# A four-layer graph network on one core: match-and-replace sort, squares on ScalarE, per-unit slot products, counts spread by TensorE, another order

**Profile.** One profiled execution on the slowest core, in us unless ns is written; L12 is line 12 of the kernel. 1 busy time (PEld: TensorE's weight loads), 2 busy tenths in 40 slices (PEclk: granted clock), 3 DMA queues, 4 the chain that ended last, 5 costly groups with the idle time before them and its releaser, 6 DMA issues.

```text
span 1529.1 us, 33204 instructions
## 1 busy us (share of the span) xinstructions
PE 1307.5 (86%) x10223; PEld 687.4 (45%) x10223; DVE 1394.1 (91%) x4066; ACT 1230.3 (80%) x1703; POOL 869.4 (57%) x1173
## 2 busy tenths in 40 slices
PE   3888888888888898988888988888888889888884
PEld 2544444444444444544444544444444445444442
DVE  7799999989999899998989999899898998989964
ACT  1598888888878888887888878888788977878994
POOL 1355665755556655556655656655566554666564
PEclk9999999999989999998999999999899998999997
DMA  2001000111000111000100000101000000000000
GB/s 55 18 26 29 12 22 26 29 29 28 12 19 25 28 28 28 4 28 25 28 28 28 4 24 28 28 28 28 4 24 28 28 28 4 24 28 28 18 12 14
DMA packets 78709, 35.59 MB, mean 23 GB/s; under 512 B 37392, under 2 KB 78352, under 8 KB 78608
## 3 DMA queue, kind: packets, MB, share of 16 engines
q1 hardware_dynamic: 78608, 34.59, 8.1%
HBM read 21.99 MB, written 12.58 MB: 23 GB/s over the span
## 4 chain that ended last, share of the span: by engine, by line
DVE 53%; PE 20%; issue 13%; ACT 8%; POOL 4%; DVEq 1%; ACTq 0%; POOLq 0%
DVE srt_w L1190 12%; DVE pair L1368 9%; DVE srt L1183 6%; PE ps_v L900 5%; PE ps_v L889 4%; DVE pair L1370 4%; POOL sq L514 3%; DVE ln_sum L1257 3%; PE ps_a L926 2%; ACT wbuf L678 2%; DVE perm L1252 2%; DVE h L1268 2%; ACT hbuf L673 2%; PE ps_a L936 2%; DVE xc L1259 2%
## 5 line engine op out<-in xcount | busy, mean ns | idle before, releaser
L668 ACT ACTIVATE sbuf<-ps_v,b1c 128x1024 f32<-128x1024 f32 x288 | 326.2, 1133 | 59.8 <-PE ps_v L889 59.8
L889 PE MATMUL ps_v<-ebuf,w1z 64*128 64x512 f32 x1152 | 366.3, 700 | 0.2
L900 PE MATMUL ps_v<-hbuf,w2bd 64*64 64x512 f32 x2304 | 338.8, 660 | 30.3 <-ACT wbuf L678 30.3
L673 ACT ACTIVATE hbuf<-sbuf 128x1024 f32<-128x1024 f32 x288 | 312.3, 1084 | 0.0
L678 ACT ACTIVATE wbuf<-ps_v 128x1024 f32<-128x1024 f32 x288 | 303.5, 1054 | 4.8 <-DVE pair L1368 3.2
L1368 DVE SCALAR_TENSOR_TENSOR pair<-wbuf,einv,pair 128x512 f32<-128x512 f32 x384 | 287.9, 750 | 3.9 <-ACT wbuf L678 3.4
L1190 DVE SCALAR_TENSOR_TENSOR srt_w<-srt_w,srt 128x128 f32<-128x128 f32 x640 | 282.1, 502 | 0.4
L514 POOL TENSOR_TENSOR sq<-xc 128x256 f32<-128x256 f32 x128 | 123.9, 968 | 148.4 <-DVE xc L1259 148.2
L518 POOL TENSOR_TENSOR var<-var,eps 128x4 f32<-128x4 f32 x128 | 51.0, 398 | 269.3 <-DVE var L1264 269.3
L879 PEld LDWEIGHTS ps_arg<-ranked,c16s 128*128 128x128 f16 x1792 | 86.7, 102 | 242.4 <-issue 170.1
L664 ACT ACTIVATE ebuf<-ps_arg 128x512 f32<-128x512 f32 x288 | 177.5, 616 | 6.3 <-PE ps_arg L879 6.3
(11 more groups left out here) (193 smaller groups left out, 2459.1 us busy)
## 6 DMA issues: line engine op xcount, KB each, us to landing
adj_t<-in_adj SPq DMA_DIRECT2D x32, 256.0 KB, 2.9
adj_c<-in_adj SPq DMA_DIRECT2D x32, 256.0 KB, 3.4
x_t<-in_x SPq DMA_DIRECT2D x32, 128.0 KB, 3.0
x_h<-x SPq DMA_DIRECT2D x32, 128.0 KB, 1.7
x_h<-h SPq DMA_DIRECT2D x32, 128.0 KB, 1.8
out<-ofin SPq DMA_DIRECT2D x32, 128.0 KB, 2.0
c32s<-in_table SPq DMA_DIRECT2D x1, 387.0 KB, 5.5
c16s<-in_table SPq DMA_DIRECT2D x1, 384.0 KB, 4.3
```

What stands on the lines that cost most here:

```text
L668: act.activation(sbuf1[q][:, :], ps_v1[:, :], ACT.Exp, bias=b1c[:, 0:1]).then_inc(s1_done, 1)
L673: act.activation(hbuf[q][:, :], sbuf1[q][:, :], ACT.Ln, bias=1.0).then_inc(h_done, 1)
L889: m = pe.matmul(ps_v1[:, 512 * i:512 * i + 512], w1z[k, i, :], e_of(u)[k, :], start=True, stop=True)
L900: m = pe.matmul(ps_v2[o, 512 * e:512 * e + 512], w2bd[k, k], hbuf[q][k, 512 * i:512 * i + 512], start=True, stop=True)
```

**Starting point.**

| | us |
|---|---|
| median of three runs | 1532.03 (1530.54 to 1534.24) |
| profiled execution, its own time | 1530.85 |
| its span | 1529.1 |
| VectorE (DVE) busy | 1394.1 (91%) |
| TensorE (PE) busy | 1307.5 (86%) |
| ScalarE (ACT) busy | 1230.3 (80%) |
| GpSimd (POOL) busy | 869.4 (57%) |
| chain that ended last | DVE 53%, PE 20%, issue 13%, ACT 8%, POOL 4% |

**Reference program.**

```python
def layer0(x, L, theta):            # Chebyshev, 4 orders
    z_prev = x; out = z_prev @ theta[0]; z_curr = L @ x; out = out + z_curr @ theta[1]
    for k in (2, 3):
        z_next = 2.0 * L @ z_curr - z_prev
        out = out + z_next @ theta[k]; z_prev, z_curr = z_curr, z_next
    return out
def layer1(x, A, W):                # normalised graph convolution
    A = A + eye; r = where(A.sum(-1) > 0, A.sum(-1) ** -0.5, 0)
    return relu((r[:, :, None] * A * r[:, None, :]) @ (x @ W))
def layer2(x, adj, beta):           # cosine attention
    cos = (x @ x.T) / (norm(x) * norm(x).T + 1e-7)
    return softmax(beta * cos + where(cos < 0, -1e9, 0) + 10 * adj) @ x
def layer3(x, d, W1, b1, W2, b2):   # radial filters, one for each edge
    e = exp(-10 * (d[..., None] - 0.1 * arange(150)) ** 2)
    w = ssp(ssp(e @ W1 + b1) @ W2 + b2)          # ssp(v) = softplus(v) - log 2
    return sum(x[:, :, None, :] * w, axis=2)
for f in (layer0, layer1, layer2, layer3):
    h = maximum(layernorm(x), 0); x = x + f(h, ...)
```

**Modification.**

- The six removals between the seven sort rounds blank what a round found by a match-and-replace of its eight values (preceded by a small memset), where before all values not below the eighth were multiplied by zero.
- The four layer-norm squares of a tile and the square for the norms move from GpSimd to ScalarE.
- The weights of the Chebyshev layer are folded as theta1 - 3 theta3 (before theta1 - theta3), so that the subtraction of b3x2 goes; a plain copy on ScalarE makes d1.
- Each unit has its own two factors and its own product on GpSimd; before, the first six units were multiplied in pairs on VectorE.
- The counts are transposed on TensorE, copied by ScalarE to four rows, and spread by selector matrices; before, GpSimd built four diagonal matrices.
- The slot tables of all four engines are another order.

```diff
-        FIRST, OF_PAIR, PAIRS = (0, 2, 4), (0, 0, 1, 1, 2, 2, 3, 4, 5), 6
...
-            def ln_square(ln, v, a, o):
-                pool.wait_ge(ln["xc"], v)
-                pool.tensor_tensor(o[:, :, :], a[:, :, :], a[:, :, :], ALU.mult).then_inc(ln["sq"], 1)
...
-            def count_diag(T, k, p):
-                pool.wait_ge(cnt_done, T + 1)
-                upto(pool, delta_done, T)
-                pool.tensor_tensor(diag[:, :, :], id16.unsqueeze(1).broadcast_to([128, G, 128]), bc(cnt[:, :], 128),
-                                   ALU.mult).then_inc(diag_done, 1)
...
-            def product(t, u, prods):
-
-                if u in FIRST:
-                    return
-                j = OF_PAIR[u]
-                v = PAIRS * t + j + 1
-                pool.wait_ge(t2_done, UNITS * t + u + 1)
-                if j == 0:
+            def product(t, u, q, prods):
+
+                v = UNITS * t + u + 1
+                pool.wait_ge(t2_done, v)
+                if u == 0:
                     upto(pool, lq_done, LQ_PARTS * (t - 1))
-                a = pair[j % 2]
-                o = odd[:, :, :] if u == 7 else prods[:, :, 128 * min(j, 4):128 * min(j, 4) + 128]
-                pool.tensor_tensor(o, a[:, :, 0, :], a[:, :, 1, :], ALU.mult).then_inc(prod_done, 1)
-                def times(o, x, c, r):
-                    return pool.tensor_tensor(prods[:, :, o:o + r], prods[:, :, o:o + r], x[:, :, c:c + r], ALU.mult)
-                if u >= 7:
+                a, b = t2[q][:, :, 0, :], t2[q][:, :, 1, :]
+                j = slice(128 * (u // 2), 128 * (u // 2) + 128)
+                if u % 2 == 0:
+                    pool.tensor_tensor(prods[:, :, j], a, b, ALU.mult).then_inc(prod_done, 1)
+                else:
+                    upto(pool, fold_done, 5 * t + u // 2)
+                    pool.tensor_tensor(odd[:, :, :], a, b, ALU.mult).then_inc(prod_done, 1)
                     pool.wait_ge(prod_done, v)
-                if u == 7:
-                    times(384, odd, 0, 112)
+                    r = 128 if u < 7 else 112
+                    j = slice(128 * (u // 2), 128 * (u // 2) + r)
+                    pool.tensor_tensor(prods[:, :, j], prods[:, :, j], odd[:, :, 0:r], ALU.mult).then_inc(fold_done, 1)
                 if u == 8:
-                    times(QE, odd, 112, 16)
-                    times(QE + 80, prods, QE + 112, 8)
-                    times(QG, prods, QG + 4, 4).then_inc(fold_done, 1)
+                    pool.wait_ge(prod_done, v)
+                    for o, x, c, r in ((QE, odd, 112, 16), (QE + 80, prods, QE + 112, 8), (QG, prods, QG + 4, 4)):
+                        m = pool.tensor_tensor(prods[:, :, o:o + r], prods[:, :, o:o + r], x[:, :, c:c + r], ALU.mult)
+                    m.then_inc(fold_done, 1)
...
-                a, b = ((0, 256), (256, QEND))[i]
-                if i:
-                    act.wait_ge(fold_done, T + 1)
-                else:
-                    act.wait_ge(prod_done, PAIRS * T + 2)
+                a, b, n = ((0, 256, 2), (256, QEND, 5))[i]
+                act.wait_ge(fold_done, 5 * T + n)
                 upto(act, stail_step, TAIL * (T - 1))
                 act.activation(lq[p][:, :, a:b], prod[p][:, :, a:b], ACT.Ln).then_inc(lq_done, 1)
 
+
+            def ln_square(ln, v, a, o):
+                act.wait_ge(ln["xc"], v)
+                act.activation(o[:, :, :], a[:, :, :], ACT.Square).then_inc(ln["sq"], 1)
+
+            def norm_square(T, k, p):
+                act.wait_ge(h2_done, T + 1)
+                act.activation(sq2[:, :, :], h2[:, :, :], ACT.Square).then_inc(nsq_done, 1)
+
+            def copy_cntT(T, k, p):
+                act.wait_ge(cntT_pe, T + 1)
+                act.copy(cntT[:, :], ps_rank16[0:G, 0:128]).then_inc(cntT_done, 1)
...
+            def copy_d1(T, k, p):
+                act.wait_ge(g1_pe, T + 1)
+                act.copy(d1[:, :, :].rearrange("n g f -> n (g f)"), ps_a[:, 0:256]).then_inc(g1_done, 1)
...
-            def delta(T, k, p):
-
-                pe.wait_ge(diag_done, T + 1)
+            def cntT_mm(T, k, p):
+                pe.wait_ge(cnt_done, 2 * T + 2)
                 upto(pe, permT_done, T)
                 upto(pe, check_step, CHECKS * T)
+                pe.transpose(ps_rank16[0:G, 0:128], cnt16[:, :], id16).then_inc(cntT_pe, 1)
+
+            def delta(T, k, p):
+
+                pe.wait_ge(cntT_done, T + 1)
                 for g in range(G):
                     o = ps_rank[:, 128 * g:128 * g + 128]
                     pe.matmul(o, id16, c16s[:, H_CMAT:H_CMAT + 128], start=True, stop=False)
-                    pe.matmul(o, c16s[:, H_P128:H_P128 + 128], diag[:, g, :], start=False, stop=False)
-                    m = pe.matmul(o, diag[:, g, :], c16s[:, H_N128:H_N128 + 128], start=False, stop=True)
+                    q = slice(H_SEL + 128 * g, H_SEL + 128 * g + 128)
+                    w = slice(H_NSEL + 128 * g, H_NSEL + 128 * g + 128)
+                    pe.matmul(o, c16s[0:G, q], cntT[:, :], start=False, stop=False)
+                    m = pe.matmul(o, cntT[:, :], c16s[0:G, w], start=False, stop=True)
                 m.then_inc(delta_done, 1)
...
                 dve.wait_ge(sort_step, SORT_STEPS * T + 2 * r + 1)
+                dve.memset(gate[:, :], 0.0)
                 for g in range(G):
-                    v = (srt_w if r else adj_t[p])[:, g, :]
-                    m = dve.scalar_tensor_tensor(out=srt_w[:, g, :], in0=v, scalar=srt[:, g, 8 * r + 7:8 * r + 8], in1=v,
-                                                 op0=ALU.is_lt, op1=ALU.mult)
+                    m = dve.match_replace(srt_w[:, g, :], srt[:, g, 8 * r:8 * r + 8], (srt_w if r else adj_t[p])[:, g, :], 0.0)
                 m.then_inc(sort_step, 1)
...
+                dve.wait_ge(cnt_done, 2 * T + 1)
+                dve.tensor_copy(cnt16[:, :], cnt[:, :]).then_inc(cnt_done, 1)
...
-                dve.wait_ge(cnt_done, T + 1)
-                dve.tensor_tensor(cnt16[:, :], cnt[:, :], cnt[:, :], ALU.max)
...
-            def cheb_d1(T, k, p):
-                dve.wait_ge(g1_pe, T + 1)
-                dve.wait_ge(g3_done, T + 1)
-                dve.tensor_tensor(d1[:, :, :], ps_a[:, 0:256].rearrange("n (g f) -> n g f", g=G), b3x2[:, :, 0:F],
-                                  ALU.subtract).then_inc(g1_done, 1)
...
             def tree(t, u, q, i):
                 w = wbuf[q][:, :].rearrange("k (h s n) -> k h s n", h=2, s=4)
-                w = w[:, :, 0:2, :] if i else w[:, :, 2:4, :]
-                a = pair[OF_PAIR[u] % 2][:, :, :, :]
+                a = t1[q][:, :, :, :]
+                b = t2[q][:, :, :, :]
                 g = UNITS * t + u
-                second = u - 1 in FIRST
-                if i:
+                if i == 0:
+                    dve.wait_ge(w_done, g + 1)
+                    dve.tensor_scalar(a, w[:, :, 2:4, :], einv[:, 0:1], None, ALU.add).then_inc(t1_done, 1)
+                else:
                     dve.wait_ge(t1_done, g + 1)
-                else:
-                    dve.wait_ge(w_done, g + 1)
-                    if second:
-                        dve.wait_ge(t2_done, g)
-                    else:
-                        upto(dve, prod_done, PAIRS * t + OF_PAIR[u] - 1)
-                if i or second:
-                    m = dve.scalar_tensor_tensor(out=a, in0=w, scalar=einv[:, 0:1], in1=a, op0=ALU.add, op1=ALU.mult)
-                else:
-                    m = dve.tensor_scalar(a, w, einv[:, 0:1], None, ALU.add)
-                m.then_inc(t2_done if i else t1_done, 1)
+                    upto(dve, prod_done, g - 1)
+                    dve.scalar_tensor_tensor(out=b, in0=w[:, :, 0:2, :], scalar=einv[:, 0:1], in1=a, op0=ALU.add, op1=ALU.mult)\
+                        .then_inc(t2_done, 1)
...
-                m = dve.tensor_tensor(th[r, 0:2, r], thin[r, 0:2, :], thin[r, 2:4, :], ALU.subtract)
+                dve.tensor_tensor(th[r, 0, r], thin[r, 0, :], thin[r, 2, :], ALU.subtract)
+                m = dve.scalar_tensor_tensor(out=th[r, 1, r], in0=thin[r, 3, :], scalar=-3.0, in1=thin[r, 1, :],
+                                             op0=ALU.mult, op1=ALU.add)
```

More of the change, by code:

```diff
@@ L66 @@
 NC32 = 774
[L67 to L76, removed]
@@ L77 @@
-DVE_AT = {"counts": 0, "lnA1": 1, "lnB1": 2, "ln_var_A1": 3, "ln_var_B1": 3, "ln_out_A1": 4, "split_parts": 4,
[3 rows of a table removed]
[L81 to L85, removed]
+H_ID, H_CMAT, H_IOTA, H_SEL, H_NSEL = 0, 128, 256, 384, 384 + 128 * G
@@ new lines @@
+H_ARGW = 384 + 256 * G
+NC16 = H_ARGW + 128 * SG
+PE_AT = {"adjT": 0, "cntT_mm": 2, "delta": 5, "hT0": 6, "rank_mm": 7, "cheb3": 9, "h2T_mm": 9, "cheb2": 13,
+    "nT_mm": 13, "cheb1": 14, "D_mm": 14, "rank_parts0": 14, "cheb0": 16, "dots": 19, "rank_parts1": 24, "hT1": 24,
+    "pT_mm": 24, "sT_mm": 27, "att_mm": 27, "hw": 28, "sperm": 29, "permT": 30, "gcn_mm": 32}
```

(61 more changed lines are left out.)

**Forecast.** The prediction took VectorE to bound the kernel, falling about 60 us while ScalarE rose 82 us; a period of 44.7 us, 1.4 us less on some 31 tiles, gave 1487 us, range 1435 to 1570.

**Effect.** Change in run time: -7.7%.

The kernel after takes 1411.9 us (median; 1411.4 to 1412.3) against 1531.3 us before: the ratio is 0.923, with a 95% interval of 0.919 to 0.926.

What follows compares the result with a forecast made beforehand.

Steps and rivals of the forecast that it cites:

- The price of the new removal: Sort on VectorE: match-and-replace about 277 ns plus perhaps 100 ns load, with six memsets a tile; 318 us becomes 290 to 300.
- case for a slower kernel: Sort on VectorE: serial load and replace over 500 ns together, VectorE gains 60 us, time near 1560 us; chance of slower 0.34.
- The pairs: Slot products on VectorE: three of nine units swap a 750 ns scalar-tensor-tensor for a 484 ns tensor-scalar, saving 26 us.
- the subtraction: Chebyshev subtraction leaves VectorE for ScalarE: 32 x 417 ns, 13 us off VectorE.
- the prediction's 41: VectorE's work per tile after the change, in us, once it falls by about 60 us in all.
- The load on ScalarE: ScalarE takes five squares, the d1 copy and a counts copy: 2.6 us a tile, 82 us in all, rising to 41 a tile.
- The period: Time per tile: VectorE and ScalarE at 41 us, TensorE close behind, so likeliest about 44.7 us, 1.4 us less than before.

**Why the prediction was wrong.**

**Main cause.** The kernel before waited on VectorE, and VectorE waited on GpSimd. The sort's removals were scalar-tensor-tensors with two SBUF inputs. Beside GpSimd's work a group of four, one for each graph of a tile, took up to 4.91 us instead of 1.13 us, and all of them 318 us. Match-and-replace reads one input for each instruction and took 216 to 217 us in every run that had it, with GpSimd busy from 777 to 933 us. Put alone into the kernel before it saved 58 us (1526.6 to 1468.5 us); taken alone out of the kernel after, it cost 127 us (1411.9 to 1539.0 us), the whole gain. The cause is shown from the other side too: with GpSimd's closing sums (the additions of a tile's logarithms) cut to a few columns and VectorE's queue untouched, the old removals fell to 257 us and the kernel, in a single execution, to 1459.4 us.

The rule of the Trainium skill, SBUF — State Buffer, section "SBUF: two separate sides", is that a VectorE instruction in a two-port mode, or one with two SBUF inputs beside a GpSimd instruction that reads SBUF, shares one pair of ports with GpSimd as an exclusive lock, for the whole instruction. The trace agrees for GpSimd's wide instructions: single removals ran from 335 to 2704 ns, and the 128 that took more than 400 ns, each beside a GpSimd instruction of 64 columns or more, had GpSimd busy for 94% of their time. It does not bear out "the whole instruction" for narrow ones: 307 removals beside GpSimd instructions of at most 32 columns alone, many of these powers of 1.0 us and longer, averaged 343 ns, as if undisturbed, and there the measurement decides. The Trainium skill, VectorE: DVE Perf Modes, section "Two Vector instructions with no wait between them", has the match load and replace as "two instructions, one input each"; the replaces, 270 to 283 ns in all 768 rows of the kernel after, 674 of them beside GpSimd instructions of 64 columns or more, agree.

**What bounds the kernel before.** The prediction named VectorE. Right: it was busy 176.9 of 190 us in a steady stretch and held 53% of the chain, and an edit to its removals alone saved 58 us. One part of the way from there to the time is open. With that edit TensorE's mean granted clock rose from 0.929 to 0.971: at its lower level, 1.2 GHz, it stood for some 216 us of the trace before and 85 us then, and the same matmuls were busy 1307.5 and 1249.6 us. In the kernel after it was 0.949 and some 145 us. How much of the gain came through the clock, no run shows.

**The price of the new removal: the step that failed first.** The prediction put the match-and-replace at 277 ns plus a load of 100 ns, as if they stood end to end, and came to 290 to 300 us, a saving of about 25 us. Measured: 217 us, a saving of 101 us. No row of the kernel before showed the load; it measured 82 ns. Neighbours on VectorE overlap, so a load and a replace of 82 and 276 ns cost some 0.27 us together, and four with their memset about 1.1 us. The prediction saw that the old removals waited, 502 against 341 ns on average, but took no wait off the sum: it compared a disturbed price with an undisturbed one that was too high. Its case for a slower kernel, a load and a replace of over 500 ns together, falls by the same 0.27 us.

**The other waits: a missing term.** Three other steps of VectorE were not in the sum: perm (the matrices that put the nodes in ranked order), h (the layer norm's output for the last layer) and nz (the flags of the nonzero distances). They cost 87.3 us before and 46.6 us after (39.9 + 30.3 + 17.1 against 24.1 + 13.9 + 8.6), with the same work. In the old order the 32 long ones of 128 perm instructions, all 32 of h and the 18 long ones of 32 of nz ran beside wide instructions of GpSimd, nearly all of them slot products. In the new one 30 of h and all of nz meet nothing on GpSimd, and perm runs almost wholly beside a power over four columns, 1.45 us long, and takes 246 to 259 ns. With the new order put on the old code, they fell to 46.7 us as well. One wait grew: the addition of the convolution's result to x went from 15.8 to 22.7 us.

**The work taken from VectorE.** The pairs were put at 26 us and measured 22 us (380.8 to 358.4 us for both groups of slot products); the subtraction is 13.4 us. The sizes were right, and their worth was not: with the pairs on VectorE and the squares on GpSimd again, the new kernel took 1411.0 us, no more than the kernel after. In sum VectorE lost 156 us of busy time and not 60. (Less 60 us, 1394.1 us would be 41.7 us a tile; the prediction's 41 is a slip that counts little.)

**The load on ScalarE.** The prediction added 82 us. The new instructions were busy 96 us by themselves, and yet ScalarE's busy time rose by 43 us, from 1230.3 to 1273.5, since neighbours overlap there too. The squares on ScalarE gained nothing: with the five put back on GpSimd the new kernel took 1404.4 us.

**The period.** The forecast was 44.7 us a tile, from ScalarE at 41 us and some loss; the 3.7 us of loss had no working of their own. From 300 to 1300 us the kernel after ran 211 units, nine to a tile, so 42.7 us a tile, and the kernel before 194, so 46.4 us. Over the 32 tiles TensorE was busy 40.3 us a tile, ScalarE 39.8 and VectorE 38.7, so the loss on top of the fullest engine was about 2.4 us. A steady stretch shows the three nearly full at once: TensorE at 179.8, ScalarE at 177.8 and VectorE at 172.1 of 190 us.

**The order.** The prediction gave it no term. The new code with the squares on GpSimd took 1404.4 us in the new order and 1540.6 us in the old one, where VectorE's busy time was 89 us longer for the same instructions and TensorE's 67 us, at a mean granted clock of 0.929 against 0.964. Neither the order nor the new steps were a gain by themselves, with slots chosen by hand for the steps that only one of the two orders has: the new order on the old code, with its diagonal matrices on GpSimd, took 1660.1 us, and the new steps in the old order, match-and-replace among them, the 1540.6 us, 72 us more than match-and-replace alone. So about half of the gain is the sort alone. The other half came with the order together with the steps that it was laid out for, and only with the new removal; the counts by selectors and the folded theta were not tried apart from the order, and their shares stay open.

**What to carry to other kernels.**

Where an instruction's mean lies well above its minimum, the mean is not its price: look at what another engine does beside it, and take the wait off the sum when the new form does not share what it waited for. Price a train of short instructions by the busy time of the train, not by the sum of their durations. An engine at 57% can set the time through one at 91%, and not its busy time but the kind of instruction that it runs beside the other decides: here the wide ones cost, the powers over four columns did not. What paid here was another form for the instruction that waited (58 us alone) or less of the work that it met (70 us, in a kernel that leaves out sums); moving the squares and slot products between the engines was worth nothing.

**What was not expected of the hardware.**

- GpSimd's long power instructions over four columns do not hold VectorE up: removals that met only instructions of at most 32 columns averaged 343 ns, those that took more than 400 ns had all met one of 64 columns or more.
- A one-input tensor-scalar on VectorE also waits on GpSimd: in the kernel before, the 18 of 32 nz instructions that ran beside GpSimd's work took 733 ns on average and the 14 without it 276 ns, and perm's took 244 to 777 ns.
- Match-value load and replace cost no more than an undisturbed scalar-tensor-tensor: about 1.1 us for four of either over 128 elements.
- A wait that is removed turns up in part elsewhere: the removals lost 101 us when only they were changed, and VectorE's busy time fell by 70 us.
